# Row attention stage: other line loads, an unrolled end, another order of the transposes

## The edit

- Each group has its own number of loaded lines: 0, 1, 1, 2 in the first four, 1 and 2 in turn in the next 24, and all 4 in the last four. Loaded and turned lines share one ring of 16. In all 56 lines are loaded instead of 48.
- In the loop TensorE transposes the exps of g+1 directly after the first part of the projection, ahead of the line transposes; ScalarE copies them out ahead of its lines.
- The last four iterations are written out on each engine. The energies of the first column group and the statistics' transposes stand ahead of the last two row sums; ScalarE copies one of the two statistics; VectorE takes the last two copies of qk_own, which were GpSimd's; the energies of the second column group come ahead of the first transposes of the joined sums.
- Wv is loaded in four parts from iteration 5 and split in iterations 10 to 12; the first column tile is loaded into xb in four parts from iteration 14, split and given its bias in iterations 19 to 22. Before, they were loaded and split in the last seven iterations.
- The sums of the last four groups, instead of two, are copied directly from ost into the tile of the first column group.
- The small biases and gamma are loaded with w_qk, the bias bv is replicated by the host.

The diff, cut to its core:

```diff
-LOADED = (2, 1)
+LOADED = (0, 1, 1, 2) + (1, 2) * 12 + (4, 4, 4, 4)
+LINE_RING = 16
-WV_AT = NR - 7
-COLS_AT = NR - 6
-WV_SPLIT = NR - 4
-LATE = 2
+WV_AT = 5
+WV_SPLIT = 10
+FIRST_COLS_AT = 14
+FIRST_SPLIT = 19
+LATE = 4
...
         def _(sp):
...
+                if WV_AT <= g < WV_AT + CK:
+                    part = slice((g - WV_AT) * C, (g - WV_AT + 1) * C)
+                    sp.dma_start(xb[:, g - WV_AT, :], w_v[:, part]).then_inc(wv_in, 16)
...
+                if FIRST_COLS_AT <= g < FIRST_COLS_AT + LINES:
+
+                    sp.wait_ge(wv_split, CK)
+                    part = slice((g - FIRST_COLS_AT) * C, (g - FIRST_COLS_AT + 1) * C)
+                    sp.dma_start(xb[:, g - FIRST_COLS_AT, :], x_cols[0, :, part]).then_inc(first_in, 16)
...
+            load_lines(row(NR - 1))
+            load_cols(group(NR + 1))
+            late_sums(row(NR - 4))
+            store_sums(row(NR - 4))
+            load_early_sums(c0)
+            late_sums(row(NR - 3))
+            store_sums(row(NR - 3))
+            late_sums(row(NR - 2))
+            late_sums(row(NR - 1))
+            store_sums(row(NR - 2))
+            store_sums(row(NR - 1))
...
         def _(act):
...
+            keep_lower(row(NR - 2))
+            exps(row(NR - 3))
+            pt_high(row(NR - 3))
+            exps(row(NR - 2))
+            turn_even(row(NR - 1), 0, 1)
+            keep_lower(row(NR - 1))
+            pt_high(row(NR - 2))
+            turn_even(row(NR - 1), 1)
+            exps(row(NR - 1))
+            keep_row_sums()
+            pt_high(row(NR - 1))
+            exps(c0)
+            row_factor(c0)
+            pt_high(c0)
...
         def _(pe):
...
-            for g in range(-3, NR):
-                now, project, energy, weigh = row(g), row(g + 3), group(g + 2), group(g + 1)
+            c0 = group(NR)
+            for g in range(-3, NR - 4):
+                now, project, energy, weigh = row(g), row(g + 3), row(g + 2), row(g + 1)
                 if now:
                     row_sums(now)
-                if project:
-                    project_other(project)
-                    turn_x(project, 0, 1)
-                    project_own(project)
-                    turn_x(project, 1, 2)
+                project_other(project)
                 if weigh:
                     transpose_exps(weigh)
-                if project:
-                    turn_x(project, 2)
+                turn_x(project, 0, 1)
+                project_own(project)
+                turn_x(project, 1)
                 if energy:
                     energies(energy)
-                if g == NR - 2:
-                    transpose_stats()
-            c0 = group(NR)
+            row_sums(row(NR - 4))
+            transpose_exps(row(NR - 3))
+            project_other(row(NR - 1))
+            energies(row(NR - 2))
+            turn_x(row(NR - 1), 0, 1)
+            project_own(row(NR - 1))
+            transpose_exps(row(NR - 2))
+            turn_x(row(NR - 1), 1)
+            energies(row(NR - 1))
+            row_sums(row(NR - 3))
+            energies(c0)
+            transpose_stats()
+            row_sums(row(NR - 2))
+            transpose_exps(row(NR - 1))
+            row_sums(row(NR - 1))
+            transpose_exps(c0)
             column_sums(c0, 0)
             column_sums(c0, 1)
-
-            pe.wait_ge(stat_ok, 4)
+            energies(group(NR + 1))
+
+            pe.wait_ge(stat_top_ok, 2)
+            pe.wait_ge(stat_sum_ok, 2)
             transpose_joined(c0, 0)
```

More of the change, by code:

```diff
@@ L39 @@
 GP = LINES * P
-LOADED = (2, 1)
-LOADED_MOST = max(LOADED)
-TURNED_TWO = 2 * LINES - sum(LOADED)
-TURNED_ALL = H // LINES // 2 * TURNED_TWO
+LOADED = (0, 1, 1, 2) + (1, 2) * 12 + (4, 4, 4, 4)
+LOADED_TO = [sum(LOADED[:g]) for g in range(H // LINES + 1)]
 PAIRS = LINES // 2
@@ L61 @@
 SMALL = 6
+SMALLS = 3
 def wait(engine, sem, count):
@@ L95, in loads, with loaded, lines_landed @@
         return self.n // ring + 1
+    def loaded(self):
+        return LOADED[self.n]
     def turned(self, r):
-        first = self.n // 2 * TURNED_TWO + self.s * (LINES - LOADED[0])
-        return first + r - LOADED[self.s]
+        return self.n * LINES - LOADED_TO[self.n] + r - self.loaded()
     def turned_lines(self):
[L104 to L111, removed]
+        return range(self.loaded(), LINES)
+    def lines_landed(self):
+        return sum(LOADED[g] > 0 for g in range(self.n % L_RING, self.n + 1, L_RING)) * 16
     def all_line(self, r):
@@ L123, in group, with criss_cross @@
     return Group(u) if 0 <= u < NR + NC else None
-def criss_cross(nc, x_rows, x_lines, x_cols, w_qk, w_v, b_qk, b_v, gamma, scratch, out):
+def criss_cross(nc, x_rows, x_lines, x_cols, w_qk, w_v, b_v, scratch, out):
     ctx = ExitStack()
@@ L228, in criss_cross @@
         stat_mm = sem("stat_mm")
-        stat_ok = sem("stat_ok")
+        stat_top_ok = sem("stat_top_ok")
+        stat_sum_ok = sem("stat_sum_ok")
         small = sem("small")
@@ L249, in row_queries, with new_of, own_lines @@
             return qk_row[:, g.s, PAIRS * P:2 * PAIRS * P].rearrange("p (s n) -> p s n", s=2)
+        def new_of(g):
+            new = qk_row[:, g.s, :].rearrange("p (m n) -> p m n", n=P)[:, :, 0:WH]
+            return new.rearrange("p (k s) (w b) -> p b k s w", k=2, b=2)
+        def own_lines():
+            return qk_own[:, :, :].rearrange("p k (w s h) -> p h k s w", s=2, h=H // 2)
         def half_rows(half):
             return slice(half * CQ, (half + 1) * CQ)
+        wqk = wqk_all[:, 0:CK * P].rearrange("p (k n) -> p k n", n=P)
+        bqk = wqk_all[:, CK * P:CK * P + 2]
+        gam = wqk_all[:, CK * P + 2:CK * P + 3]
+        pt_row = joined[:, :, 0:OWN]
         def x_tile(g):
@@ L268, in x_row @@
         def x_row(g, r):
-            if r >= LOADED[g.s]:
-                return x_turned[:, g.turned(r) % T_RING, :]
-            return x_lines_in[:, g.n % L_RING, r * C:(r + 1) * C]
+            return row_lines[:, g.line(r) % LINE_RING, :]
         def x_col_slot(c):
-            return S_RING + c.n % C_RING
+            return S_RING + (c.n - 1) % C_RING
         def x_col(c, r):
+            if c.n == 0:
+                return xb[:, r, :]
             return tiles[:, x_col_slot(c), r * C:(r + 1) * C]
@@ L295, in tile_done @@
             def tile_done(g):
-                sp.wait_ge(xt_mm, g.turned(LINES))
+                sp.wait_ge(qk_mm, g.n + 1)
+                wait(sp, xt_mm, g.turned(LINES))
             def load_x(g):
@@ L305, in load_lines @@
             def load_lines(g):
[L306 to L312, removed]
+                if not g.loaded():
+                    return
+                wait(sp, z_mm, (g.n - L_RING) * LINES + g.loaded())
+                first = g.n % L_RING * LINES
+                sp.dma_start(row_lines[:, first:first + g.loaded(), :].rearrange("p r n -> p (r n)"),
+                             x_lines[LOADED_TO[g.n] * P:LOADED_TO[g.n + 1] * P]
+                             .rearrange("(p r) n -> p (r n)", r=g.loaded())).then_inc(xt_in[g.n % L_RING], 16)
             def load_cols(c):
-                if c.n < C_RING:
+                if c.n <= C_RING:
                     tile_done(last_in_slot(x_col_slot(c)))
@@ L379, in _ @@
             load_x(row(6))
-            for g in range(NR):
+            for g in range(NR - LATE):
                 if row(g + AHEAD):
                     load_x(row(g + AHEAD))
[L383 to L394, removed]
-                store_sums(row(g))
+                if WV_AT <= g < WV_AT + CK:
+                    part = slice((g - WV_AT) * C, (g - WV_AT + 1) * C)
+                    sp.dma_start(xb[:, g - WV_AT, :], w_v[:, part]).then_inc(wv_in, 16)
+                if g == WV_AT + CK:
+                    sp.dma_start(gbv[:, :], b_v).then_inc(b_in, 16)
+                if FIRST_COLS_AT <= g < FIRST_COLS_AT + LINES:
+                    sp.wait_ge(wv_split, CK)
+                    part = slice((g - FIRST_COLS_AT) * C, (g - FIRST_COLS_AT + 1) * C)
+                    sp.dma_start(xb[:, g - FIRST_COLS_AT, :], x_cols[0, :, part]).then_inc(first_in, 16)
+                if row(g + 3):
+                    load_lines(row(g + 3))
+                store_sums(row(g))
+            load_lines(row(NR - 1))
[9 more added lines that the diff above has]
+            store_sums(row(NR - 1))
+            load_cols(group(NR + 2))
+            load_cols(group(NR + 3))
             tile_done(last_in_slot(sums_slot(group(NR + 1))))
@@ L401, in _ @@
             for u in range(NR, NR + NC):
-                c, after, ahead = group(u), group(u + S_RING), group(u + C_RING)
+                c, after, ahead = group(u), group(u + S_RING), group(u + C_RING + 1)
                 if after:
@@ L434, in keep_own @@
                     pool.wait_ge(const_ok, 4)
[L435 to L438, removed]
+                new, own = new_of(g), own_lines()
+                for pair in range(PAIRS if g.n < NR - 1 else 1):
```

(138 more changed lines are left out.)

34 lines of the change are left out of this document (15 added, 19 removed).

## What the kernel has to compute

```python
q = einsum('oc,bchw->bohw', Wq, x) + bq      # 64 channels
k = einsum('oc,bchw->bohw', Wk, x) + bk      # 64 channels
v = einsum('oc,bchw->bohw', Wv, x) + bv      # 512 channels
energy_H = einsum('bchw,bciw->bhwi', q, k)   # along the column, diagonal at -inf
energy_W = einsum('bchw,bchj->bhwj', q, k)   # along the row
attn = softmax(concatenate([energy_H, energy_W], -1), -1)
out = einsum('bciw,bhwi->bchw', v, attn_H) + einsum('bchj,bhwj->bchw', v, attn_W)
return gamma[0] * out + x
```

## The kernel as it stood

| | |
|---|---|
| median of 3 runs | 515.87 us (514.59 to 544.71) |
| the profiled execution | 514.53 us, span 513.0 us on its slowest core |
| spans of the cores | 510.7 to 513.0 us |
| TensorE (PE) busy | 475.5 us, 93% of the span |
| VectorE (DVE), ScalarE (ACT), GpSimd (POOL) busy | 313.7, 221.6, 287.3 us |
| DMA | 115.55 MB, mean 225 GB/s |
| the chain that ended last | PE 86%, ACT 4%, DMA 3%, issue 3% |

### Profiler output for the unedited kernel

One profiled execution on the slowest core, in us unless ns is written; L12 is line 12 of the kernel. 1 busy time (PEld: TensorE's weight loads), 2 busy tenths in 40 slices (PEclk: granted clock), 3 DMA queues, 4 the chain that ended last, 5 costly groups with the idle time before them and its releaser, 6 DMA issues.

```text
span 513.0 us, 11258 instructions; the slowest of 8 cores (510.7 to 513.0 us)
## 1 busy us (share of the span) xinstructions
PE 475.5 (93%) x3190; PEld 370.5 (72%) x3190; DVE 313.7 (61%) x622; ACT 221.6 (43%) x587; POOL 287.3 (56%) x297
## 2 busy tenths in 40 slices
PE   2899999999999999975999999999999999999997
PEld 1766667767777676634878888888888888888885
DVE  0355545455545555557767676767776777677773
ACT  1455555555455555463344244424442444244410
POOL 1365555555566666454754755475547564666460
PEclk9989999999999999997999999999999999999999
DMA  8999999999999999966464586457755775578222
GB/s 229 314 337 297 301 300 305 299 290 301 282 323 262 314 298 276 320 192 157 155 190 146 158 248 197 153 160 229 197 167 162 213 213 161 163 206 234 95 82 83
DMA packets 26769, 115.55 MB, mean 225 GB/s; under 512 B 3262, under 2 KB 3262, under 8 KB 16606
## 3 DMA queue, kind: packets, MB, share of 16 engines
q1 hardware_dynamic: 26710, 114.83, 73.9%
HBM read 81.20 MB, written 33.55 MB: 224 GB/s over the span
## 4 chain that ended last, share of the span: by engine, by line
PE 86%; ACT 4%; DMA 3%; issue 3%; DVE 1%; SPq 1%; ACTq 0%; DVEq 0%
PE ps_y L980 11%; PE ps_y L982 11%; PE ps_y L981 11%; PE ps_z L928 11%; PE ps_t L936 6%; PE ps_t L970 6%; PE ps_y L849 5%; PE ps_p L914 3%; DMA tiles<-x_rows 3%; PE ps_z L955 3%; PE ps_z L953 3%; PE ps_z L954 3%; PE ps_y L867 3%; PE ps_y L869 3%; PE ps_y L868 3%
## 5 line engine op out<-in xcount | busy, mean ns | idle before, releaser
L454 POOL TENSOR_TENSOR x_lo<-tiles,x_hi 128x512 fp32r<-128x512 f32 x64 | 82.5, 1291 | 105.2 <-ACT x_hi L552 105.1
L448 POOL TENSOR_TENSOR t_lo<-tiles,t_hi 128x1024 fp32r<-128x1024 f32 x29 | 68.5, 2363 | 67.9 <-ACT t_hi L498 67.7
L980 PE MATMUL ps_y<-wv_hi,t_hi 128*128 128x512 f32 x256 | 105.9, 414 | 0.6 <-DVE t_lo L726 0.6
L562 ACT ACTIVATE t_hi<-ps_t 128x512 fp32r<-128x512 f32 x64 | 38.1, 595 | 148.3 <-PE ps_t L970 148.2
L982 PE MATMUL ps_y<-wv_hi,t_lo 128*128 128x512 f32 x256 | 100.4, 392 | 0.0
L981 PE MATMUL ps_y<-wv_lo,t_hi 128*128 128x512 f32 x256 | 99.8, 390 | 0.0
L460 POOL TENSOR_TENSOR xb<-tiles,gbv 128x512 f32<-128x512 f32 x64 | 82.5, 1290 | 1.2 <-DVE ost L756 1.2
L756 DVE SCALAR_TENSOR_TENSOR ost<-ps_y,scale,xb 128x512 f32<-128x512 f32 x64 | 48.0, 750 | 45.2 <-PE ps_y L982 43.7
L442 POOL COPY qk_own<-qk_row 64x128 f32<-64x128 f32 x128 | 52.1, 407 | 35.1 <-DVE qk_row L644 22.6
L721 DVE COPY x_turned<-ps_t 128x512 f32<-128x512 f32 x40 | 27.7, 691 | 62.5 <-PE ps_t L936 62.5
L726 DVE TENSOR_TENSOR t_lo<-ps_t,t_hi 128x512 fp32r<-128x512 f32 x64 | 44.1, 690 | 26.9 <-ACT t_hi L562 26.8
(11 more groups left out here) (75 smaller groups left out, 880.3 us busy)
## 6 DMA issues: line engine op xcount, KB each, us to landing
tiles<-x_rows SPq DMA_DIRECT2D x31, 1024.0 KB, 10.4
row_sums<-ost SPq DMA_DIRECT2D x64, 256.0 KB, 6.9
tiles<-x_cols SPq DMA_DIRECT2D x16, 1024.0 KB, 9.5
tiles<-row_sums SPq DMA_DIRECT2D x15, 1024.0 KB, 7.7
out<-ost SPq DMA_DIRECT2D x15, 1024.0 KB, 6.1
x_lines_in<-x_lines SPq DMA_DIRECT2D x16, 512.0 KB, 8.9
x_lines_in<-x_lines SPq DMA_DIRECT2D x16, 256.0 KB, 8.0
tiles<-x_rows SPq DMA_DIRECT2D x4, 256.0 KB, 7.9
```

What stands on the lines that cost most here:

```text
L448: nc.gpsimd.tensor_tensor(own_part(t_lo, g), own_tile(g), f32(own_part(t_hi, g)), ALU.subtract).then_inc(own_lo_ok, 1)
L454: nc.gpsimd.tensor_tensor(x_lo[:, r, :], x_col(c, r), f32(x_hi[:, r, :]), ALU.subtract).then_inc(xcl_ok, 1)
L980: nc.tensor.matmul(bank, t_hi[:, r, l], wv_hi[:, ck, :], start=ck == 0, stop=False)
```

## Expected

The prediction took nearly full DMA to cap the row stage, where TensorE works almost without pause. Gains of 5 + 1 + 5 + 3 = 14 us were to bring 515.9 to 502 us, between 495 and 511.

## Measured

Slower: a run takes 1.5% more time than it did.

The changed kernel takes 523.1 us (median of 4 runs) against 515.7 us; the ratio is 1.0149, with a 95% interval of 1.0077 to 1.0221. So it is slower; whether by 2% is not settled. Ratios here are of executions in the fast state alone, in which no die has a lower granted clock and a longer time than the other. The profiled execution has spans of 514.3 to 520.8 us on its cores, 510.7 to 513.0 before.

What follows compares the result with a forecast made beforehand.

Steps and rivals of the forecast that it cites:

- I count 5 us for this stage: Mid row stage: gain of 5 us left from up to 13 us, with DMA as the cap.
- The bound by bytes: Fifth to twenty-eighth group: 49.3 MB with the added 2.1 MB, 159 us at a rate of 310, against 162 us now.
- The gain of the exps' order: Row stage: exps transposed ahead of the lines remove TensorE's 0.48 us wait per group, up to 13 us in 28 groups.
- The cap of 310: Mid row stage: the DMA rate assumed for moving 49.3 MB over 24 groups, giving 159 us.
- Loads issued some 20 us ahead of their use, landing in 10, can absorb several microseconds more: Mid row stage: early-issued loads have slack of several microseconds beside the added bytes; part of the 5 us count.
- The boundary: Row stage's end: 5 us from ten fewer turned lines, 3 us from the written-out order, a lost wv_hi wait included.
- The column stage is unchanged: Column stage, after the boundary: no gain or loss entered in the sum.
- The start: Start of the kernel: 1 us gained from the shorter list of transfers.

Runs made afterwards that it cites:

- few bytes and spread pieces: Changed kernel with GpSimd's mid-stage work later, one piece per iteration, and eight Wv and column-tile transfers cut to 16 of 128 partitions; 0.9850 of the kernel before.

## Looking back

### Why the prediction was wrong

It forecast 502 us, between 495 and 511; the kernel takes 523.1, against 515.7 before.

**Main cause.** The change moved the split of Wv and of the first column tile into the middle of the row stage: ScalarE makes the high halves, GpSimd the low halves from them. GpSimd's part was placed where GpSimd arrives over a group earlier than ScalarE makes its input. It then sat idle for up to 9.64 us. Behind this wait in its program stood t_lo, the low half of the next rows, which TensorE's projection needs, and TensorE waited for t_lo 9.7 us in all. Groups 9 to 13 took 33.2 us instead of 26.3, groups 18 to 24 47.9 instead of 39.8. Part of that is clock: between 104 and 132 us the slowest core was granted 0.88 on average after the stalls, where it had been at the full 2.4 GHz; by estimate from that figure this is worth up to 3.4 us (0.12 of 28). With GpSimd's pieces put two groups later and nothing else changed, the kernel went from 1.0149 to 0.9974 of the old time, 9 us. With seven eighths of the moved bytes left out and GpSimd's order kept, it stayed at 1.0167. Over the whole kernel the change lost 13.6 us between groups 9 and 24 and 5.2 us in the column stage, and won 11.6 us from group 24 to the first product with Wv.

**The step that failed: "I count 5 us for this stage", a gain.** The sum weighed one TensorE wait against bytes. It gave the moved split no price on ScalarE and GpSimd and never asked at what time each of the two reaches it. The change's two constants, and the fact that GpSimd's program stands at group g when ScalarE's stands at g - 2, were in the code. From group 9 to 24 the change lost 13.6 us (15.0 in the two stretches, with 1.4 won between them) where 5 were to be won. The bound by bytes was mis-sized too: it set 159 us of DMA time against 24 groups of 6.74 us, 162 us. No row has 6.74. The trace of the kernel before has 159.1 us for 24 groups, 6.63 each, so by its own bound nothing was left to gain.

**The gain of the exps' order: right in kind, and uncapped.** The forecast was that transposing the exps ahead of the lines removes TensorE's wait of 0.48 us per group, up to 13 us in all, and that full DMA cuts this to 5. Done alone in the old kernel, without the added bytes, the reordering brought 6.5 us (0.9873), and 5.7 us of it lie between groups 9 and 24 (93.6 instead of 99.3 us, 0.38 us per group). DMA rose to 327 GB/s in a window of 28 us with no wait for a load. The cap of 310 was the rate of a stretch in which no load was waited for. The kernel before had itself carried more, 342 GB/s in its first groups (window, busy us of each engine, granted clock, DMA share, GB/s):

```profile
20.00:34.00 14.00, 11.91 (x91) 8.07 (x86) 5.36 (x14) 6.33 (x19) 7.80 (x10) 0.88 1.01 342
```

The Trainium skill's HBM Reference, in its Specifications, gives about 358 GB/s for each core when both of a pair stream; an estimate by it puts the 49.3 MB of those 24 groups at 138 us, not 159. The most in a window of 28 us shown here is 335 GB/s, in the changed kernel, which doesn't contradict it.

**"Loads issued some 20 us ahead of their use, landing in 10, can absorb several microseconds more": held only while GpSimd's stalls hid the bytes.** The 2.1 MB stayed in the queue as a backlog, by estimate of about 7 us (2.1 MB at some 300 GB/s): on the slowest cores line loads landed in 14 to 17 us instead of 8 to 9, and single ones in up to 25. With GpSimd's pieces two groups later, this was the next limit: TensorE waited up to 9.2 us for lines. With GpSimd's work later and in single pieces, leaving out seven eighths of the bytes was worth 9 us (1.0024 to 0.9850). In the change as it stands leaving them out brought nothing. There the stalls of GpSimd gave the queue its time back: a line load asked for at 99.9 us, before the first stall ended, landed after 18.9 us, and one asked for at 120.0 us after 9.6. So fewer bytes alone brought nothing, the later GpSimd work alone 1.75% in pairs and 1.25% in single pieces, and single pieces with few bytes 3%. Of what single pieces with all bytes lost in groups 9 to 24 against the exps' order alone, 4.5 us stay with few bytes: groups 9 to 13 take 27.1 instead of 25.1 us and groups 18 to 24 40.1 instead of 37.6. The added work on ScalarE and GpSimd, which the sum had put at nothing, is their likely source: TensorE waits 7.7 us for the exps there between 95 and 195 us, against 3.5 with the order alone. No run tested that work by itself.

**The boundary: underestimated.** 5 us for ten lines no longer turned and 3 us for the new order were forecast. From group 24 to the first product with Wv the changed kernel takes 44.8 us instead of 56.4 (medians of the cores), 11.6 us less; with the exps' order alone it is 54.8, so 10 us belong to the rest: the lines, the written-out order and the split moved away, which no run separates. Between 235 and 240 us the clock of the slowest core is now granted at 1.00 (2.4 GHz), where it was 0.50 (1.2 GHz) after a stretch with TensorE idle for 3.3 of 5 us. One of the eight cores still has 0.63 there.

**"The column stage is unchanged": wrong.** From the first to the last product with Wv it takes 270.2 us instead of 265.0. Two column tiles (2 MB) and the small copies stand in the queue ahead of the sums of the second column group, which land 12.93 us after they are asked for; VectorE's join of them with the column's own sums waits 6.5 us, and between 260 and 270 us the granted clock is 0.83. With the sums asked for ahead of the two tiles the stage takes 267.2 us. The 2 us that remain were not traced.

**The start: a loss, hidden.** A gain of 1 us was forecast from a shorter list of transfers. The first row sums, whose lines are now all turned and none loaded, start at 30.4 us instead of 26.7, 3.7 us later. With the exps' order alone they start at 28.8, so about 2 us of this come with the order; what delays the rest was not tested. The shorter groups win 3.5 us back, and by group 9 the two kernels are level (86.2 and 86.0).

Left open: why single pieces of GpSimd's work came out 0.5% behind pairs (1.0024 and 0.9974), when they also had the column tile loaded one group later; the two kernels differ in that as well. Also not tried: the change with GpSimd's pieces later and the column sums asked for first, with all of its bytes.

### What to carry to other kernels

In a software pipeline over several engines the same loop index is a different time on each of them; before putting work into an engine's program, look up in the trace when that engine gets there, when the input will exist, and what urgent work stands behind. In this stage, at a DMA share of 0.94 to 1.02, 2.1 MB added within a few groups stayed as lateness of the loads behind them, and cost time once these landed later than they were needed. So price added transfers by where they stand and what waits behind them, not by the mean over the stage. When two causes hide each other, change both one by one and together: each alone misleads.

### What the runs showed of the hardware

- In windows of 28 us the DMA share was 0.97 at 294 GB/s and 1.01 at 303 in the kernel before, 1.02 at 327 with the exps' order alone and 1.02 at 335 in the changed kernel. The share alone did not tell how much more the queue could carry.
- The granted clock fell inside the row stage, to 0.88 on average between 104 and 132 us, after TensorE had waited for t_lo; on that core it had been 1.00 from 34 us on. In the kernel with few bytes and spread pieces the median core had 0.998 over the whole span.
- On SyncE's queue the small copies of sums are not free: eight of them took 5.54 us to issue, 0.69 us each, ahead of what the next stage needed.
